# Quantising the last stage's weights on ScalarE during an earlier stage, and adding the rope's parts on VectorE

## The diff under test

The loading, summing and rounding of the feed-forward's three weight matrices moves into the stage of queries, keys and values. There ScalarE does it between its copies, in one pass over 128 by 2048 elements per pair of tiles: three passes sum absolute values (pairs 0 to 2), and four passes for each matrix scale, limit and round it (pairs 5 to 16). TensorE adds the sums over the partitions after pair 3. The rounded matrices (bf16, 512 KB each) are written to DRAM and read back at the start of the feed-forward, and their scales stay in SBUF. The addition of the rope's two parts goes from GpSimd to VectorE, right behind the multiplications of the same pair. In that stage the loops over the pairs of TensorE, ScalarE and VectorE are written out in place of being loops of the program.

```diff
+            gate_up = args["ffn_gu"].rearrange("(c p) n -> p c n", p=P)
+            for k in range(2):
+                sp.dma_start(part[k].rearrange("p (c n) -> p c n", c=2), gate_up[:, :, k * F:(k + 1) * F])\
+                    .then_inc(part_in[k], 16)
+            sp.dma_start(part[2].rearrange("p (c n) -> p c n", n=D),
+                         args["ffn_down"].rearrange("(c p) n -> p c n", p=P)).then_inc(part_in[2], 16)
             sp.wait_ge(v_copied, PAIRS + 2)
             sp.dma_start(vcls, qkv[0:NB, CLS, 2 * D:3 * D]).then_inc(vcls_out, 16)
+            for k, to in enumerate((wq_dram[0], wq_dram[1], wdq_dram)):
+                sp.wait_ge(weight_steps, PASSES * (k + 1))
+                sp.dma_start(to, rounded[k][:, :]).then_inc(weights_out, 16)
+            sp.wait_ge(weights_out, 3 * 16)
...
-            def add(k):
-                pool.wait_ge(turned, k + 3)
-                nc.gpsimd.tensor_tensor(qkv[:, bass.ds(2 * k, 2), 0:2 * D], straight[:, :, :], crossed[:, :, :],
-                                        ALU.add).then_inc(added, 1)
-
             root(0)
             root(1)
             root(2)
             with pool.Fori(0, PAIRS - 3) as k:
                 root(k + 3)
-                add(k)
-            add(PAIRS - 3)
-            add(PAIRS - 2)
...
+            for k in range(PAIRS):
+                turn(k, k % 2)
+                if k == 3:
+                    pe.wait_ge(consts, 6)
+                    pe.wait_ge(sums_done, 3)
+                    nc.tensor.matmul(ps_total[:, :], ones[:, :], sums[:, :], start=True, stop=True)\
+                        .then_inc(total_done, 1)
...
+            steps = Steps(act, weight_steps, 3 * PASSES)
+            go = steps.then_wait
+
+            def absolute_sum(k):
+                act.wait_ge(part_in[k], 16)
+                nc.scalar.activation(rounded[k][:, :], part[k][:, :], ACT.Abs, accum_out=sums[:, k:k + 1])\
+                    .then_inc(sums_done, 1)
+
+            def scale_up(k):
+                act.wait_ge(wscale_done, 1)
+                go(nc.scalar.activation(part[k][:, :], part[k][:, :], ACT.Copy, scale=wscale[:, k:k + 1], bias=MAGIC))
+
+            def least(k):
+                go(nc.scalar.activation(part[k][:, :], part[k][:, :], ACT.Relu, bias=above[:, :]))
+
+            def most(k):
+                go(nc.scalar.activation(part[k][:, :], part[k][:, :], ACT.Relu, scale=-1.0, bias=two[:, :]))
+
+            def ternary(k):
+                go(nc.scalar.activation(rounded[k][:, :], part[k][:, :], ACT.Copy, scale=-1.0, bias=1.0))
+
             copy_x(0, 0)
-            all_turns(act, turn)
+            act.wait_ge(consts, 6)
+            for k in range(PAIRS):
+                turn(k, k % 2)
+                if k < 3:
+                    absolute_sum(k)
+                if k >= 5:
+                    (scale_up, least, most, ternary)[(k - 5) % PASSES]((k - 5) // PASSES)
...
+                dve.wait_ge(turned, k + 3)
+                nc.vector.tensor_tensor(qkv[:, bass.ds(2 * k, 2), 0:2 * D], straight[:, :, :], crossed[:, :, :],
+                                        ALU.add).then_inc(added, 1)
...
+                    dve.wait_ge(total_done, 1)
+                    go(nc.vector.tensor_scalar(winv[:, :], ps_total[:, :], 1.0 / (F * D), 1e-5, ALU.mult, ALU.max))
+                    go(nc.vector.reciprocal(wscale[:, :], winv[:, :]))
+                    nc.vector.reciprocal(winv[:, :], wscale[:, :]).then_inc(wscale_done, 1)
...
-def bitlinear_ffn(nc, H, att, args, out):
+def bitlinear_ffn(nc, H, att, wq_dram, wdq_dram, winv, args, out):
...
+            sp.dma_start(wo[:, :, :], args["att_wo"].rearrange("(c p) n -> p c n", p=P)).then_inc(w_in, 16)
             for k in range(2):
-                sp.dma_start(wf[:, :, k * F:(k + 1) * F], gate_up[:, :, k * F:(k + 1) * F]).then_inc(part_in[k], 16)
-            sp.dma_start(wdf[:, :, :], args["ffn_down"].rearrange("(c p) n -> p c n", p=P)).then_inc(part_in[2], 16)
-            sp.dma_start(wo[:, :, :], args["att_wo"].rearrange("(c p) n -> p c n", p=P)).then_inc(w_in, 16)
+                sp.dma_start(wq[:, k, :], wq_dram[k]).then_inc(wq_in, 16)
+            sp.dma_start(wdq.rearrange("p c d -> p (c d)"), wdq_dram).then_inc(wq_in, 16)
...
-            pe.wait_ge(sums_done, 1)
-            nc.tensor.matmul(ps_aoT[:, 0, 0:3], ones[:, :], sums[:, :], start=True, stop=True).then_inc(total_done, 1)
-            pe.wait_ge(wq_done, 3)
...
+            pe.wait_ge(wq_in, 3 * 16)
...
-            parts = [wf[:, :, 0:F], wf[:, :, F:2 * F], wdf[:, :, :]]
-            rounded = [wq[:, :, 0:F], wq[:, :, F:2 * F], wdq[:, :, :]]
-            for k in range(3):
-                act.wait_ge(part_rounded, k + 1)
-                nc.scalar.activation(rounded[k], parts[k], ACT.Copy, bias=-MAGIC).then_inc(wq_done, 1)
...
-            setup = Steps(dve, m.sem("dve_setup"), 100)
-            go = setup.then_wait
-
-            parts = [wf[:, :, 0:F], wf[:, :, F:2 * F], wdf[:, :, :]]
-            for k, part in enumerate(parts):
-                dve.wait_ge(part_in[k], 16)
-                last = v.tensor_reduce(sums[:, k:k + 1], part, axis=AX.XY, op=ALU.add, apply_absolute_value=True)
-            last.then_inc(sums_done, 1)
             dve.wait_ge(w_in, 16)
-            dve.wait_ge(total_done, 1)
-            go(v.tensor_scalar(winv[:, :], ps_aoT[:, 0, 0:3], 1.0 / (F * D), 1e-5, ALU.mult, ALU.max))
-            go(v.reciprocal(wscale[:, :], winv[:, :]))
-            go(v.reciprocal(winv[:, :], wscale[:, :]))
-            for k, part in enumerate(parts):
-                go(v.tensor_scalar(part, part, wscale[:, k:k + 1], MAGIC, ALU.mult, ALU.add))
-                v.tensor_scalar(part, part, MAGIC - 1, MAGIC + 1, ALU.max, ALU.min).then_inc(part_rounded, 1)
```

More of the change, by code:

```diff
@@ L1486, in _, with queries_keys_values @@
                 add_routed(token_tile)
-def queries_keys_values(nc, H, qkv, class_keys, vcls, args):
+def queries_keys_values(nc, H, qkv, class_keys, vcls, wq_dram, wdq_dram, winv, args):
     G = AH // 2
+    F = 4 * D
+    PASSES = 4
     with ExitStack() as stack:
@@ L1510, in queries_keys_values @@
         kpad = m.sb("kpad", [P, AH, 64])
+        part = [m.sb(f"part{k}", [P, 2 * F]) for k in range(3)]
+        rounded = [m.sb(f"rounded{k}", [P, 2 * F], BF16) for k in range(3)]
+        sums = m.sb("sums", [P, 3])
+        wscale = m.sb("wscale", [P, 3])
+        above = m.sb("above", [P, 1])
+        two = m.sb("two", [P, 1])
+        ones = m.sb("ones", [P, P])
         ps_xT = m.ps("ps_xT", [P, 2, 2 * P])
@@ L1514, in queries_keys_values @@
         ps_v = [m.ps(f"ps_v{b}", [P, 2, D]) for b in range(2)]
+        ps_total = m.ps("ps_total", [P, 3])
         ps_kT = ps_qk[1].rearrange("p s j d -> p (s j d)").rearrange("p (g t) -> p g t", g=G)
@@ L1534, in queries_keys_values @@
         vcls_out = m.sem("vcls_out")
+        part_in = [m.sem(f"part_in{k}") for k in range(3)]
+        sums_done = m.sem("sums_done")
+        total_done = m.sem("total_done")
+        wscale_done = m.sem("wscale_done")
+        weight_steps = m.sem("weight_steps")
+        weights_out = m.sem("weights_out")
         PAIRS = NT // 2
@@ L1570, in _ @@
             nc.gpsimd.memset(kpad[:, :, :], 0.0).then_inc(zeroed, 1)
+            nc.gpsimd.memset(above[:, :], 1.0 - MAGIC).then_inc(consts, 1)
+            nc.gpsimd.memset(two[:, :], 2.0).then_inc(consts, 1)
+            nc.gpsimd.memset(ones[:, :], 1.0).then_inc(consts, 1)
             pool.wait_ge(zeroed, 1)
@@ L1624, in _ @@
             turn_x(0)
-            all_turns(pe, turn)
+            for k in range(PAIRS):
[5 more added lines that the diff above has]
+                        .then_inc(total_done, 1)
             pe.wait_ge(turned, PAIRS + 1)
@@ L1709, in turn @@
                     rotate(k, b)
+            steps = Steps(dve, m.sem("dve_scale"), 2)
+            go = steps.then_wait
             for k in range(2):
@@ L1714, in _ @@
             moments(2)
-            all_turns(dve, turn)
+            for k in range(PAIRS):
+                turn(k, k % 2)
+                if k == 3:
+                    dve.wait_ge(total_done, 1)
+                    go(nc.vector.tensor_scalar(winv[:, :], ps_total[:, :], 1.0 / (F * D), 1e-5, ALU.mult, ALU.max))
+                    go(nc.vector.reciprocal(wscale[:, :], winv[:, :]))
+                    nc.vector.reciprocal(winv[:, :], wscale[:, :]).then_inc(wscale_done, 1)
             dve.wait_ge(high_done, 1)
@@ L2157, in bitlinear_ffn @@
         ident16 = m.sb("ident16", [P, P], BF16)
-        ones = m.sb("ones", [P, P])
         mhalf = m.sb("mhalf", [P, 1])
@@ L2161, in bitlinear_ffn @@
         wo = m.sb("wo", [P, 2, D])
-        wf = m.sb("wf", [P, 2, 2 * F])
-        wdf = m.sb("wdf", [P, FC, D])
         wq = m.sb("wq", [P, 2, 2 * F], BF16)
         wdq = m.sb("wdq", [P, FC, D], BF16)
-        sums = m.sb("sums", [P, 3])
-        wscale = m.sb("wscale", [P, 3])
-        winv = m.sb("winv", [P, 3])
```

(31 more changed lines are left out.)

## The program it belongs to

```python
def _apply_rope(x, cos, sin):
    d2 = x.shape[-1] // 2
    x1, x2 = (x[..., :d2], x[..., d2:])
    x_flip = jnp.concatenate([-x2, x1], axis=-1)
    return x * cos + x_flip * sin
...
def _weight_quant(w):
    scale = 1.0 / jnp.clip(jnp.mean(jnp.abs(w)), 1e-05)
    wq = jnp.clip(jnp.round(w * scale), -1.0, 1.0) / scale
    return w + jax.lax.stop_gradient(wq - w)
...
def _bitlinear(x, w):
    return jnp.einsum('bsi,oi->bso', _act_quant(x), _weight_quant(w))
gate = jax.nn.silu(_bitlinear(x, w_gate))
up = _bitlinear(x, w_up)
return _bitlinear(gate * up, w_down)
...
h = h + _L1_attn_ref(_layernorm(h, axis=-1), L1_attn_W_Q, L1_attn_W_K, L1_attn_W_V, L1_attn_W_O)
h = h + _L1_ffn_ref(_layernorm(h, axis=-1), L1_ffn_w_gate, L1_ffn_w_up, L1_ffn_w_down)
```

## Baseline

| | us |
|---|---|
| median of 3 executions | 2383.3 (2379.25 to 2383.46) |
| the profiled execution: its own time | 2381.77 |
| the profiled execution: span of the trace | 2380.0 |
| busy: TensorE, VectorE, ScalarE, GpSimd | 2076.4, 1838.5, 1028.7, 894.7 |
| mean of VectorE's operations on two operands of 128 by 1024, fp32 (L1327, in the page) | 1.218 |

### One profiled run, no edit

One profiled execution on the slowest core, in us unless ns is written; L12 is line 12 of the kernel. 1 busy time (PEld: TensorE's weight loads), 2 busy tenths in 40 slices (PEclk: granted clock), 3 DMA queues, 4 the chain that ended last, 5 costly groups with the idle time before them and its releaser, 6 DMA issues. The chain is left out here.

```text
span 2380.0 us, 42172 instructions
## 1 busy us (share of the span) xinstructions
PE 2076.4 (87%) x13616; PEld 1728.5 (73%) x13616; DVE 1838.5 (77%) x4164; ACT 1028.7 (43%) x1843; POOL 894.7 (38%) x1213
## 2 busy tenths in 40 slices
PE   6984988887689999999999999869789999956776
PEld 4653777776579999999999999867666666634443
DVE  4873999999468788899998998768746556537997
ACT  1111333332343455555665555311135445526776
POOL 2455999987214600000000000564544334304554
PEclk9997999999679999999999999969969999968999
DMA  2114000000102244767777775230000000010000
GB/s 62 53 44 190 0 0 0 0 0 1 45 5 103 97 138 157 213 206 213 212 211 214 212 210 162 76 90 0 1 2 3 1 2 1 2 58 9 20 22 21
DMA packets 81776, 181.97 MB, mean 76 GB/s; under 512 B 11599, under 2 KB 48528, under 8 KB 80289
## 3 DMA queue, kind: packets, MB, share of 16 engines
q1 hardware_dynamic: 64544, 153.62, 21.2%
q0 software_dynamic: 6272, 16.85, 2.2%
q10 hardware_dynamic: 10880, 10.49, 1.3%
HBM read 147.02 MB, written 33.64 MB: 76 GB/s over the span
## 5 line engine op out<-in xcount | busy, mean ns | idle before, releaser
L1222 PE MATMUL ex_ps_up<-ex_xThigh,ex_highrouted 128*128 128x256 f32 x1280 | 366.1, 286 | 1.4
L1222 PE MATMUL ex_ps_up<-ex_xTlow,ex_highrouted 128*128 128x256 f32 x1280 | 360.0, 281 | 0.0
L1222 PE MATMUL ex_ps_up<-ex_xThigh,ex_lowrouted 128*128 128x256 f32 x1280 | 359.7, 281 | 0.0
L1193 POOL DMA_INDIRECT xn<-ys_dram,place x66 | 65.1, 986 | 702.5 <-DMA ys_dram<-ex_yrow 682.7
L1222 PEld LDWEIGHTS ex_ps_up<-ex_xThigh,ex_highrouted 128*128 128x128 f32 x1280 | 241.2, 188 | 8.4 <-issue 8.4
L1222 PEld LDWEIGHTS ex_ps_up<-ex_xThigh,ex_lowrouted 128*128 128x128 f32 x1280 | 241.5, 189 | 0.0
L1222 PEld LDWEIGHTS ex_ps_up<-ex_xTlow,ex_highrouted 128*128 128x128 f32 x1280 | 241.2, 188 | 0.0
L1290 ACT ACTIVATE ex_th<-ex_glc 128x256 f32<-128x256 f32 (+1 forms) x228 | 94.4, 414 | 275.5 <-DVE ex_glc L1430 275.5
L2115 DVE CUSTOM_DVE_ANT_0 at_ps_s<-at_ps_s,at_later_key 128x258 f32<-128x258 f32 (+1 forms) x512 | 168.5, 387 | 43.2 <-PE at_ps_s L1957 41.7
L1327 DVE TENSOR_TENSOR ex_lowrouted<-shared_w,ex_highrouted 128x1024 fp32r<-128x1024 f32 x160 | 194.8, 1218 | 0.0
L581 PE MATMUL rec_ps_sk<-rec_T,rec_ident 128*128 128x264 f32 (+1 forms) x480 | 130.3, 433 | 57.5 <-DVE rec_T L719 57.4
(11 more groups left out here) (303 smaller groups left out, 5380.7 us busy)
## 6 DMA issues: line engine op xcount, KB each, us to landing
shared_w<-experts_dram SPq DMA_DIRECT2D x160, 512.0 KB, 4.1
ex_wt<-experts_dram SPq DMA_DIRECT2D x40, 520.0 KB, 3.7
xs_dram<-rec_zero_rows SPq DMA_DIRECT2D x10, 1024.0 KB, 12.2
ex_xrow<-xs_dram SPq DMA_DIRECT2D x40, 256.0 KB, 3.2
ys_dram<-ex_yrow ACTq DMA_DIRECT2D x40, 256.0 KB, 4.4
ex_b<-experts_b_dram SPq DMA_DIRECT2D x41, 128.0 KB, 3.3
tok_xa<-tok_x_dram SPq DMA_DIRECT2D x16, 260.0 KB
tok_xr<-tok_xr_dram SPq DMA_DIRECT2D x16, 256.0 KB, 2.8
```

What stands on the lines that cost most here:

```text
L1193: pool.indirect_dma_start(out=routed[0:n, t % RING, k, :], out_offset=None, in_=ys, in_offset=bass.IndirectOffsetOnAxis(ap=place[k][0:n, t ...
L1222: last = nc.tensor.matmul(ps_up[h % 2][:, w, k, 0:t.cols], w13[part][t.kind][:, h, c, w, k, :], xT[x_part][t.b][:, c, 0:t.cols], start=c = ...
```

## Timing with the edit

Change in run time: -1.1%.

The change makes the kernel faster: 2354.7 us (median of four, 2351.27 to 2360.15) where the kernel before takes 2381.39 us (median of four, one more than the table above had). The ratio is 0.9888, with a 95% interval of 0.9873 to 0.9904, which is 26.7 us less (22.9 to 30.2). The profiled execution after has a span of 2349.5 us.

The account below looks back on a forecast made before the run. VectorE was taken to set the pace in queries, keys and values, just ahead of TensorE, with quantisation holding up the last stage; 21.9 plus about 2 us gained took 2383.3 to 2360 us, range 2352 to 2368.

Parts of the forecast that it names:

- Start of the feed-forward: Last stage's opening: needing only the output projection's 256 KB of weights, it starts near 2127.6 us, taking away about 21.9 us.
- The addition: Queries, keys and values: VectorE loses 2.0 us and gains 1.2 to 1.4 us per pair; TensorE becomes the limit.
- The term that was mis-sized: Pairs of queries, keys and values: some 13 pairs save 0.4 us each, about 5 us.
- The tail: End of queries, keys and values: last pass before class token's copies, and its 512 KB store, give back 2 to 4 us.
- The rival, that each of ScalarE's fifteen passes delays TensorE: Queries, keys and values: copies for TensorE delayed 1.91 us each, 28.7 against 21.9 gained, about 2390 us; slower had chance 0.03.
- The sum: Whole kernel: 21.9 us plus about 2 (net 1 to 3 in queries, keys and values), from 2383.3 to about 2360 us.

## Review

### Why the prediction was right

The main cause of the 26.7 us is that the quantisation of the last stage's weights no longer stands in front of that stage. In the kernel before, TensorE's first transpose came 25.17 us after the stage began; after the change it comes at 2.86 us, and what follows takes the same time (230.5 us in both). With the weights moved alone and the addition left on GpSimd, that head is 2.93 us and the kernel 0.9915 of its time before. The second cause, about a third as large, is the addition: with nothing else changed, moving it to VectorE gave 0.9954 and took the loop over the pairs from 97.4 to 89.5 us. The two ratios multiply to 0.987, against 0.989 for both together.

- **Start of the feed-forward.** Forecast: 21.9 us, all on the path, with the ready-made weights arriving during the first tile's chain. Measured: 22.3 us; the output projection's weights landed in 2.8 us where 3.2 were assumed. The first product with the quantised weights waits for ScalarE's copy 13.7 us into the stage; the last of the loads lands about 6 us after its issue, some 7.4 us into it.
- **The addition.** Forecast: GpSimd's addition lengthens VectorE's normalisation, and VectorE wins by doing the addition itself, after which TensorE sets the pace. The mechanism was right. Before, two instructions of 0.73 us took 2.77 us beside an addition of 2.35; with the addition on VectorE none of them takes over 0.42 us, the addition takes 1.22, and TensorE shows no wait between pairs: over 80 us of the pairs VectorE was busy for 78.66 before and 74.43 after, TensorE for 75.35 and 80.00. The Trainium skill states such a wait for VectorE's two-port modes, which an operation of this kind (`tensor_scalar`) can enter (page "SBUF — State Buffer", section "Who interferes with whom"): whoever issues first has the port pair that VectorE shares with GpSimd for the whole instruction, and the other is fully blocked. The trace agrees in length: the blocked normalisation lasted up to 2.46 us, the addition 2.35; in which mode the normalisation ran, no view shows.
- **The term that was mis-sized.** Forecast: 0.4 us per pair, about 5 us in all, taken from the idle time shown in front of TensorE's transposes. Measured: 6.23 us per pair fell to 5.62, and the pairs lost 7.7 us together. Idle time undercounts here: where nothing makes TensorE wait, the transposes start 0.17 us before the modelled end of the matmuls ahead of them (those end at 1664.06 + 1.03 = 1665.09, and the transposes start at 1664.92). So an idle gap of 0.51 us was a delay of 0.68, and one of 0.28 a delay of 0.45; and after a wait the four transposes take 0.65 us in place of 0.60. Mean gap, overlap and slower transposes (0.40, 0.17 and 0.05) make 0.62 us, against 0.61 measured.
- **The tail.** Forecast: 2 to 4 us come back at the stage's end. Measured: 3.2 us (3.88 to 7.08), of which about 2.2 lie ahead of the class keys' copy, behind the last pass, and 1.0 between that copy and the stage's end, for which the last store, 3.9 us on its way, has to land. With the rounding passes one pair earlier and the stores issued at once, the tail was 4.21.
- **The rival, that each of ScalarE's fifteen passes delays TensorE.** It falls: with the weights moved and the addition left on GpSimd, the pairs took 97.4 us, as in the kernel before, where that rival would add 28.7. The passes themselves took 1.9 to 2.0 us, as the forecast's 1.91.
- **The sum.** Forecast: 21.9 plus about 2. By stages of the traces: 22.4 plus 5.4. The gain of queries, keys and values was over twice what the sum held, because the loop gave 7.7 us where about 5 were forecast, the tail took 3.2 back, and in the traced execution the part ahead of the first rotation was 0.9 us shorter, which no step of the forecast foresaw. The traces' spans differ by 30.5 us and the medians by 26.7, since the traced execution after (2351.27 us) is the fastest of its four.
- **What stays open.** In the three profiled executions with the weights moved, the stages far ahead of the change ended 2.5 to 3.2 us sooner than before; with the addition alone and with the loops alone, within 0.3 us of before. Some 2.2 us of it arise between two transfers issued near 200 and near 612 us: that stretch took 411.2 us in those three and 413.4 to 414.6 in the others, and TensorE's granted clock over 200 to 610 us was 0.94 against 0.93, 0.93 and 0.91 of full speed. Nothing in that code differs, and why the clock does was not tested, so this time cannot be given to the change.

### What to carry to other kernels

Work on constants that opens a late stage belongs into an earlier stage's idle engine; check that its last piece, and the stores it leaves, do not stand in front of what ends that stage. Before giving a slow engine an elementwise operation to relieve a saturated one, look at what the saturated one's own instructions take while it runs: here 1.22 us of work taken off VectorE cost it 2.04. Read what a wait costs from the distance between equal instructions of two rounds, not from the idle time in front of one.

### What the runs showed of the hardware

The granted TensorE clock of a stretch can differ between two kernels whose code is the same there. The stretch from 480 to 700 us, far ahead of the change, before and then after (length; busy time of PE, PEld, DVE, ACT and POOL; granted clock as a mean over the stretch, share of DMA, GB/s):

```profile
480.00:700.00 220.00, 173.51 (x775) 147.28 (x773) 163.63 (x236) 71.80 (x121) 116.04 (x78) 0.78 0.04 14
```

```profile
480.00:700.00 220.00, 171.78 (x790) 146.77 (x789) 165.41 (x240) 73.00 (x124) 115.98 (x78) 0.81 0.04 14
```

It was 0.81 in all three profiled executions with the weights moved, and 0.78, 0.78 and 0.79 in the three others. The attention, the same code in all six, took from 401.2 to 411.1 us. Effects of 3 us were therefore read stage by stage and not from the whole time.

GpSimd's fp32 addition of 128 by 1024 took 2.35 us and VectorE's 1.22. While GpSimd's ran, VectorE's normalisation of 128 by 256 lasted up to 2.46 us in place of 0.41.
